# A selective scan whose diagonals of B are built one stage earlier and loaded from DRAM

## The chip, the cores and the metric

The kernel runs on one core of one Trainium2 chip. Its metric is device time in microseconds (us) of one execution. TensorE (PE) does the matmuls; a load of its weights is listed apart (PEld). VectorE (DVE), ScalarE (ACT) and GpSimd (POOL) do the elementwise work. SyncE's queue (SP) issues nearly all transfers. The granted clock of TensorE stands in the profile as a share of full speed: 1.00 is its level of 2.4 GHz, 0.50 its level of 1.2 GHz.

## The reference, cut to what matters

Input `x` is 2 x 2048 x 256. After a layer norm come a Mamba block (512 inner channels, 16 states), then an attention block and a block of four experts. The change touches only the first:

```python
xz = xn @ in_proj_w.T + in_proj_b; x_in, z = split(xz)
xc = silu(causal_conv4(x_in))
Bmat, Cmat = split(xc @ x_proj_w.T + x_proj_b)            # 16 states each
delta = clip(softplus(xc @ dt_proj_w.T + dt_proj_b), 1e-4, 10)
def step(h, t):                                           # 2048 steps, h is 512 x 16
    dA = exp(clip(delta_t * A, -10, 0))
    h = dA * h + delta_t * B_t * x_t
    if t % 16 == 15: h = h * min(1, 10 / norm(h))
    y_t = sum_n(C_t * h) + D * x_t
```

## The kernel before

The program is a row of phases, and each ends before the next begins. Two of them matter here.

**`projections`** goes over the sequence in four blocks of 512 steps (index i), and inside a block over the two batches (b). On VectorE a block begins with `inputs(i, 0)` and `inputs(i, 1)`: for each of four groups of 128 channels it adds the bias (L351, reads PSUM), and makes the convolution of width four with one `tensor_scalar` (L354) and three `scalar_tensor_tensor` (L358). The L358 read two tensors of SBUF, `pj_xin` and `pj_cv`. Behind them stand the softplus of delta, its clip (L382), and `ux = delta * xc` (L385, two tensors of SBUF). PE turns `ux` and B to steps on partitions. Each is then stored as a sum of three bf16 parts: ACT writes the first (L425) and the second (L432), VectorE the rests (L393), and POOL the third part, `rests` for `ux` (L201, four per batch) and one instruction for B (L208). POOL does nothing else in this phase. At the end of a block it has done `rests(i, 0)`; `rests(i, 1)` follows in the next block, and after the loop for the last one. SP stores the parts of B to `scr_bt` (L245) and those of ux to `scr_ut` (L225).

**`selective_scan`** goes over 16 blocks of 128 steps (k), and in each over 16 turns h: chunk h // 2 of 16 steps, batch h % 2. So there are 256 turns. Its parts in turn s:

- ACT makes exp(delta * A) for the next block, 64 activations (L696) spread over turns 2 to 13 by `EXPS_AT`. The first of them waits until PE has summed the previous block's chunks, since it overwrites them.
- VectorE puts the carried and rescaled state into the head of the chunk (L741), clips the exponentials of the next turn (L748, 128x1024), reduces the squares for the norm (L752) and runs the recurrence itself, a `tensor_tensor_scan` (L777, 128x1088). In turns 0, 5, 8 and 13 it also copies finished sums out of PSUM (L737).
- PE makes the inputs delta * B * x of turn s + 1: `feed` multiplies `sc_ut` (the parts of ux, stacked six high) with `sc_diag`, six matmuls (L634). `sc_diag` is B on the diagonal of a 16 x 17 mask. Then it adds up C * h over the 16 states for chunks that are done, `sums` (L650), 9 or 10 in a turn and none in turns 0 and 8.
- POOL multiplies the finished chunk with C (L821), and then builds `sc_diag` of turn s + 3: mask times `sc_bt` (L806, 96x272 bf16). Twice in a block it then also clears the heads of four chunks with a memset (L831).
- ACT squares the last state of the chunk (L707), and makes the scale of the norm from its sum (L712, L717). L717 waits until the `feed` of turn s + 2 is done.

The engines are ordered by semaphores that are written out by hand. POOL's multiplication of turn s waits for the clip of turn s + 2, so it starts together with the scan of turn s + 1.

Of the kernel before, what the change touches and what calls it, by code (L numbers as in the profile page):

```python
# [8 lines left out]
BF16 = mybir.dt.bfloat16  # L9
ALU = mybir.AluOpType  # L10
# [3 lines left out]
P = 128  # L14
# [6 lines left out]
BLK = 512  # L21
# [126 lines left out]
def projections(nc, alloc, w, xn_t, ident, scr):  # L148
# [21 lines left out]
    b_rest = sb("pj_b_rest", [P, SUB, NS])  # L170
    ps_x = [ps(f"pj_ps_x{j}", [P, BLK]) for j in range(2)]
# [16 lines left out]
    ct_first = sem("pj_ct_first")  # L188
# [3 lines left out]
    late_loads = [(w_bc, w["bc_w"]), (b_bc, w["bc_b"]), (w_dt, w["dt_w"]), (b_dt, w["dt_b"])]  # L192
    with nc.Block() as block:

        @block.gpsimd
        def _(pool):
            def rests(i, b):
                for a in range(SUB):
                    n = (i * B + b) * SUB + a
                    pool.wait_ge(u_mid, n + 1)  # L200
                    pool.tensor_tensor(ut[b][:, a, 2], u_rest[a % 2][:], ut[b][:, a, 1], ALU.subtract).then_inc(u_lo, 1)  # L201

            def turn(i, first):
# [5 lines left out]
                rests(i, 0)  # L209

            turn(0, True)
            with pool.Fori(1, NB) as i:
                turn(i, False)
            rests(NB - 1, 1)

        @block.sync
        def _(sp):
# [10 lines left out]
            def turn(i, first):  # L228
                for b in range(B):
                    sp.wait_ge(z_out, i * M2 + MI * (b + 1) + 1)  # L230
                    store("zs", zs[b], i, b, act_stored[b])
                    sp.wait_ge(xc_done, i * M2 + MI * (b + 1))
                    store("xc", xc[b], i, b, act_stored[b])
                    if b == 0 and not first:
                        sp.wait_ge(dl_done, (i - 1) * M2 + 2 * MI)
                        store("dl", dl[1], i - 1, 1, dl_stored[1])
                if not first:
                    store_ut(i - 1, 1)
                for b in range(B):
# [3 lines left out]
                    sp.wait_ge(b_lo, i * B + b + 1)  # L243
                    for part in range(3):
                        sp.dma_start(scr["bt"][part, b, bass.ds(i * BLK, BLK), :].rearrange("(a p) n -> p a n", p=P),  # L245
                                     bt[b][:, :, part]).then_inc(bc_stored[b], 16)
# [247 lines left out]
def selective_scan(nc, alloc, w, scr):  # L494
# [8 lines left out]
    mask = sb("sc_mask", [6 * CH, W1], BF16)  # L503
# [25 lines left out]
    IN_U, IN_B = 6 * B * 16, 6 * B * 16  # L529
# [14 lines left out]
    with nc.Block() as block:  # L544

        @block.sync
        def _(sp):
# [4 lines left out]
            def load_b(k, q):  # L552
                for j, (_, part) in enumerate(KCUT):
                    for b in range(B):
                        sp.dma_start(bt[q][j * CH:(j + 1) * CH, :, b, :],
                                     scr["bt"][part, b, bass.ds(k * TB, TB), :].rearrange("(c t) n -> t c n", t=CH))\
                          .then_inc(in_b[q], 16)

            def load_u(k, v):
                for j, (part, _) in enumerate(KCUT):  # L560
                    for b in range(B):
# [13 lines left out]
            def turn(k, u, m, first, last):  # L575
# [30 lines left out]
            load_b(1, 1)  # L606
# [15 lines left out]
        def _(pe):  # L622
            def feed(k, u, m, h):

                v, c, b = h // NC_, h // 2, h % 2
                s = k * NH2 + h
# [45 lines left out]
            pe.wait_ge(consts, 48)  # L672
# [11 lines left out]
        def _(act):  # L684
# [37 lines left out]
            act.wait_ge(consts, 48)  # L722
# [75 lines left out]
        def _(pool):  # L798
            def diagonal(k, u, m, h):

                s = k * NH2 + h
                if h == 0:
                    pool.wait_ge(in_b[u], IN_B * (m + 1))
                if not (isinstance(k, int) and k == 0 and h < 4):
                    pool.wait_ge(fed, s - 3)
                pool.tensor_tensor(diag[h % 4][:], mask[:].unsqueeze(1).broadcast_to([6 * CH, NS, W1]),  # L806
                                   bt[u][:, h // 2, h % 2, :].unsqueeze(2).broadcast_to([6 * CH, NS, W1]), ALU.mult)\
                    .then_inc(diag_done, 1)
# [1088 lines left out]
def program(nc, a, out):  # L1897
    with ExitStack() as ctx:
# [8 lines left out]
        def phase(step, *args):  # L1907

            with ExitStack() as own:
# [17 lines left out]
               + [("ut", (3, B, L, DI), BF16), ("bt", (3, B, L, NS), BF16)]  # L1927
# [27 lines left out]
def host_layouts(inputs):  # L1955
# [15 lines left out]
    a["mask"] = np.ascontiguousarray(np.tile(np.eye(CH, W1, 1), (6, 1)).astype(mybir.dt.np(BF16)))  # L1971
# [47 lines left out]
```

## Time and profile before

| | before |
|---|---|
| median of three runs | 3482.77 us (3479.32 to 3483.91) |
| the profiled execution's own time | 3486.39 us |
| its span, first to last instruction | 3484.7 us |
| around the span | 1.7 us |
| VectorE's 256 scans start | 438.2 to 1366.8 us |

The profile lists busy time by group of instructions, and idle time ahead of each group with what ended it. A duration includes the time for which an instruction has been started and cannot go on: two rows of the same instruction with different lengths tell such a stall.

### The profile page before, as it was taken

The numbers are of one execution on the slowest core, as the hardware profiler recorded it, in microseconds if no ns is written. First come the engines' busy times: TensorE is split into PE (matmuls) and PEld (weight loads), VectorE is DVE, ScalarE is ACT, GpSimd is POOL, SyncE is SP. The second block draws the span as 40 slices with busy tenths as digits, with TensorE's granted clock in tenths as the row PEclk, the third lists the DMA queues.
The fourth block names the chain that finished last, engine by engine and source line by source line (L and its number), as shares of the span: only waits on it lengthen the run. The fifth ranks groups of instructions, "written<-read, shape, count | busy, mean of one in ns | idle before, by whom it ended". The sixth has DMA issues, their size and how long they took to land. (4 is left out here: it accounts for less than half of the span.)

```text
span 3484.7 us, 50911 instructions
## 1 busy us (share of the span) xinstructions
PE 2553.6 (73%) x14867; PEld 1517.7 (44%) x14955; DVE 2246.1 (64%) x3649; ACT 1620.4 (47%) x3281; POOL 1364.5 (39%) x1064
## 2 busy tenths in 40 slices
PE   6888347777777777435753999899899997438994
PEld 3333136776676677333320333333333332435662
DVE  6555289999999997264444777677677772431222
ACT  3333557666767661122210566566566666301220
POOL 0111168888888885552550121221221222240003
PEclk9999669999999999767875999999999998758997
DMA  3333345454545442721333010110110100341013
GB/s 123 111 110 110 89 73 87 82 85 79 85 82 85 79 79 42 263 84 67 111 103 91 9 33 25 55 33 25 55 33 25 54 5 5 111 160 39 32 33 109
DMA packets 362446, 258.07 MB, mean 74 GB/s; under 512 B 196288, under 2 KB 317504, under 8 KB 361376
## 3 DMA queue, kind: packets, MB, share of 16 engines
q1 hardware_dynamic: 353424, 238.74, 27.2%
q0 software_dynamic: 8848, 17.18, 1.6%
q8 instruction: 87, 1.43, 0.2%
q14 instruction: 87, 0.71, 0.1%
HBM read 166.32 MB, written 89.53 MB: 73 GB/s over the span
## 5 line engine op out<-in xcount | busy, mean ns | idle before, releaser
L1458 DVE TENSOR_REDUCE at_pmx<-at_p 128x1 f32<-128x512 f32 (+3 forms) x1280 | 725.4, 607 | 300.7 <-PE at_p L1314 148.9
L1437 ACT ACTIVATE at_p<-at_p 128x1024 f32<-128x1024 f32 (+3 forms) x640 | 543.7, 893 | 272.0 <-PE at_p L1380 148.0
L821 POOL TENSOR_TENSOR sc_ring<-sc_ring,sc_ct 128x1024 f32<-128x1024 f32 x256 | 560.2, 2188 | 213.8 <-DVE sc_ring L748 212.8
L777 DVE TENSOR_TENSOR_SCAN sc_ring<-sc_ring,sc_inp 128x1088 f32<-128x1088 f32 x256 | 615.7, 2405 | 0.0
L650 PE MATMUL sc_py<-sc_ring,sc_ident 128*128 128x128 f32 x4096 | 559.5, 294 | 3.1 <-POOL sc_ring L821 3.1
L1314 PE MATMUL at_p<-at_k,at_q 96*128 96x512 bf16 (+3 forms) x1280 | 432.0, 366 | 149.5 <-DMA at_v<-scr_v 74.9
L650 PEld LDWEIGHTS sc_py<-sc_ring,sc_ident 128*128 128x128 f32 x4096 | 522.2, 205 | 3.9 <-POOL sc_ring L821 3.3
L696 ACT ACTIVATE sc_ring<-sc_dl,sc_decay 128x256 f32<-128x256 f32 x1024 | 446.1, 499 | 24.4 <-DMA sc_dl<-scr_dl 18.6
L634 PE MATMUL sc_inp<-sc_diag,sc_ut 96*128 96x272 bf16 (+4 forms) x1536 | 183.2, 257 | 293.4 <-POOL sc_diag L806 219.5
L1294 POOL TENSOR_TENSOR at_first<-at_ob,at_rec 128x512 f32<-128x512 f32 x32 | 40.7, 1271 | 816.1 <-ACT at_rec L1420 816.1
L1314 PEld LDWEIGHTS at_p<-at_k,at_q 96*128 96x128 bf16 x1280 | 115.7, 97 | 541.6 <-DVE at_pmx L1458 418.3
L1376 PE MATMUL at_p<-at_q,at_k 128*128 128x512 bf16 (+3 forms) x1193 | 337.1, 348 | 14.8 <-ACT at_p L1437 9.7
L1337 PE MATMUL at_po<-at_p,at_v 128*32 128x512 f32 (+3 forms) x2560 | 301.4, 543 | 0.0
L634 PEld LDWEIGHTS sc_inp<-sc_diag,sc_ut 96*128 96x128 bf16 x1536 | 123.1, 103 | 350.7 <-POOL sc_diag L806 173.5
L748 DVE TENSOR_SCALAR sc_ring<-sc_ring 128x1024 f32<-128x1024 f32 x256 | 241.2, 943 | 27.2 <-ACT sc_ring L696 27.2
L806 POOL TENSOR_TENSOR sc_diag<-sc_mask,sc_bt 96x272 bf16<-96x272 bf16 x256 | 167.0, 653 | 19.0 <-DMA sc_bt<-scr_bt 19.0
L1376 PEld LDWEIGHTS at_p<-at_q,at_k 128*128 128x128 bf16 x1280 | 116.5, 98 | 106.9 <-ACT at_p L1437 45.2
L1871 DVE TENSOR_TENSOR ex_hid<-ex_ph,ex_b 128x512 f32<-128x512 f32 x70 | 48.4, 691 | 159.8 <-PE ex_ph L1735 159.8
L1704 POOL DMA_INDIRECT ex_back<-scr_chosen,ex_slot x32 | 30.4, 950 | 302.0 <-DMA scr_chosen<-ex_ys 292.5
L707 ACT ACTIVATE sc_sq<-sc_ring 128x64 f32<-128x64 f32 x256 | 78.8, 308 | 136.2 <-DVE sc_ring L777 126.6
L712 ACT ACTIVATE sc_lg<-sc_ss,sc_tiny 128x4 f32<-128x4 f32 x256 | 75.7, 296 | 141.3 <-DVE sc_ss L752 140.4
L1735 PE MATMUL ex_ph<-ex_w,ex_ht 128*128 x280 | 129.0, 604 | 1.3 <-ACT ex_ht L1783 0.9
(229 smaller groups left out, 3606.6 us busy)
## 6 DMA issues: line engine op xcount, KB each, us to landing
sc_ct<-scr_ct SPq DMA_DIRECT2D x64, 512.0 KB, 17.2
sc_ut<-scr_ut SPq DMA_DIRECT2D x384, 64.0 KB, 3.3
scr_ut<-pj_ut SPq DMA_DIRECT2D x24, 512.0 KB, 4.0
scr_zs<-pj_zs SPq DMA_DIRECT2D x8, 1024.0 KB, 4.5
scr_xc<-pj_xc SPq DMA_DIRECT2D x8, 1024.0 KB, 5.0
scr_dl<-pj_dl SPq DMA_DIRECT2D x8, 1024.0 KB, 4.5
sc_dl<-scr_dl SPq DMA_DIRECT2D x16, 512.0 KB, 20.6
scr_ys<-sc_ys SPq DMA_DIRECT2D x16, 512.0 KB, 17.8
```

Of the source, the lines that this page charges most:

```text
L634: mm = pe.matmul(inp[b][:, x:y], ut[v][:, c % (NC_ // 2), b, d * P:(d + 1) * P], diag[h % 4][:].rearrange("p n w -> p (n w)")[:, x - lo:y ...
L650: mm = pe.matmul(out[:, d % 2, :, half * 4:half * 4 + 4, :], ident[:], g.rearrange("p c b t -> p b c t"), start=n == 0, stop=n == NS - 1)
L696: act.activation(ring_v[:, u * NC_:(u + 1) * NC_, :, x, 1:], dl[u][:, d].rearrange("p b (c t) -> p c b t", t=CH), ACT.Exp, scale=decay[:, ...
L748: dve.tensor_scalar(own, own, DA_MIN, None, ALU.max).then_inc(clip_done, 1)
L777: dve.tensor_tensor_scan(flat, flat, inp[b][:, 0:WS], 0.0, ALU.mult, ALU.add).then_inc(scan_done, 1)
L806: pool.tensor_tensor(diag[h % 4][:], mask[:].unsqueeze(1).broadcast_to([6 * CH, NS, W1]), bt[u][:, h // 2, h % 2, :].unsqueeze(2).broadcas ...
L821: pool.tensor_tensor(g, g, own, ALU.mult).then_inc(c_done, 1)
L1314: last = pe.matmul(p1[j % 2][:, 0:width], qs[p][j][0:6 * HD, q0:q0 + P], ks[p][j][0:6 * HD, kc * BLK:kc * BLK + width], start=True, stop=k ...
L1337: last = pe.matmul(po[32 * j:32 * j + 32, dk * P:], vs[p][:, kt, j, :], pt[n % 2][:, j, dk * P:], start=kt == 0, stop=n == last_of[qb])
L1376: last = pe.matmul(p2[s][:, j % 2, dk * P:], ks[p][j][:, kt * P:(kt + 1) * P], qs[p][j][:, qb * BLK + dk * P:(qb + 1) * BLK], start=True, ...
L1437: act.activation(pt[n % 2][:, 2 * s:2 * s + 2, dk * P:], p2[s][:, :, dk * P:], ACT.Exp, scale=float(HD) ** -0.5).then_inc(e_done, 1)
L1458: dve.tensor_reduce(pmx[:, qb % 2, a, j, kc:kc + 1], p1[j % 2][:, 0:width], AX.X, ALU.max)\
```

## The change

The diagonals are built in `projections`, on POOL, 128 steps at a time (steps on partitions) for each of the three parts of B: eight instructions of 128 x 48 x 17 elements in a block of 512 steps, behind `rests(i, 0)`. SP stores them (`scr_dg`, rows of 544 bytes instead of the 32 bytes of `scr_bt`), at the end of its block. In the scan SP loads `sc_diag` with `sc_ut`, 24 transfers of a half block in place of 12, and the 12 loads of `sc_bt` a block are gone. POOL is left with the multiplications and the memsets, PE no longer waits for `diag_done`. The clip stays one VectorE instruction of 1024 elements.

```diff
     def diagonals(i, b):                                   # new, POOL, projections
+        pool.wait_ge(b_lo, i * B + b + 1)
+        for a in range(SUB):
+            pool.tensor_tensor(dg[b][:, a], mask[:].unsqueeze(1).broadcast_to([P, 3 * NS, W1]),
+                               bt[b][:, a].rearrange("p s n -> p (s n)").unsqueeze(2)
+                               .broadcast_to([P, 3 * NS, W1]), ALU.mult).then_inc(dg_done, 1)
 ...
                 rests(i, 0)
-
+                for b in range(B):
+                    diagonals(i, b)
 ...
                 store_ut(i, 0)
+                for b in range(B):
+                    sp.wait_ge(dg_done, (i * B + b + 1) * SUB)
+                    for part in range(3):
+                        sp.dma_start(scr["dg"][part, b, bass.ds(i * BLK, BLK), :].rearrange("(a p) n -> p a n", p=P),
+                                     dg[b][:, :, part * NS:(part + 1) * NS, :].rearrange("p a n w -> p a (n w)"))\
+                          .then_inc(bc_stored[b], 16)
 ...
+                        sp.dma_start(diag[v][j * CH:(j + 1) * CH, :, b, :],
+                                     scr["dg"][other, b, bass.ds(k * TB + v * (TB // 2), TB // 2), :]
+                                     .rearrange("(c t) n -> t c n", t=CH)).then_inc(in_u[v], 16)
                         sp.dma_start(ut[v][j * CH:(j + 1) * CH, :, b, :],
 ...
             def feed(k, u, m, h):
-                pe.wait_ge(diag_done, s + 1)
-                                       diag[h % 4][:].rearrange("p n w -> p (n w)")[:, x - lo:y - lo],
+                                       diag[v][:, c % (NC_ // 2), b, x - lo:y - lo],
 ...
             def turn(k, u, m, first, last):                # POOL, scan
+                    zero = h in (4, 10) and not first and not last
+                    if zero:
+                        pool.wait_ge(y_mm, (k - 1) * 8 + 4 * (h // NC_ + 1))
                     pool.wait_ge(scan_done, s + 1)
 ...
                     pool.tensor_tensor(g, g, own, ALU.mult).then_inc(c_done, 1)
-                    if h + 3 < NH2:
-                        diagonal(k, u, m, h + 3)
-                    elif not last:
-                        diagonal(k + 1, 1 - u, m + u, h + 3 - NH2)
                     if zero:
```

POOL's order in the first block of the projections, before (`pj_bt` is B's third part, `pj_ut` that of ux):

```order
L208 TENSOR_TENSOR pj_bt<-pj_b_rest,pj_bt 128x4x16 x2
L201 TENSOR_TENSOR pj_ut<-pj_u_rest,pj_ut 128x512 x4
L212 UNCONDITIONAL_BRANCH
L212 ISA
L201 TENSOR_TENSOR pj_ut<-pj_u_rest,pj_ut 128x512
```

And in the changed kernel (`pj_dg` are the new diagonals):

```order
L217 TENSOR_TENSOR pj_bt<-pj_b_rest,pj_bt 128x4x16 x2
L203 TENSOR_TENSOR pj_ut<-pj_u_rest,pj_ut 128x512 x4
L208 TENSOR_TENSOR pj_dg<-pj_mask,pj_bt 128x816 x8
L224 UNCONDITIONAL_BRANCH
L224 ISA
L203 TENSOR_TENSOR pj_ut<-pj_u_rest,pj_ut 128x512
```

Eight instructions without a wait between them now stand between the last rest of batch 0 and the first rest of batch 1, in the loop and behind its last block alike.

POOL's order in the scan's second block, around the memset, before:

```order
L806 TENSOR_TENSOR sc_diag<-sc_mask,sc_bt 96x272
L821 TENSOR_TENSOR sc_ring<-sc_ring,sc_ct 128x64x16
L806 TENSOR_TENSOR sc_diag<-sc_mask,sc_bt 96x272
L831 MEMSET sc_ring 128x512
L821 TENSOR_TENSOR sc_ring<-sc_ring,sc_ct 128x64x16
```

And in the changed kernel:

```order
L813 TENSOR_TENSOR sc_ring<-sc_ring,sc_ct 128x64x16 x21
L816 MEMSET sc_ring 128x512
L813 TENSOR_TENSOR sc_ring<-sc_ring,sc_ct 128x64x16 x6
L816 MEMSET sc_ring 128x512
L813 TENSOR_TENSOR sc_ring<-sc_ring,sc_ct 128x64x16 x5
```

The memset now stands straight behind a multiplication; everything else between the multiplications is gone.

## Rows read from the trace of the kernel before

**Rows 1.** Windows: inputs of a projection block, its middle, the scan, 4 us of it

```profile
core 0: us, PE busy (x) PEld busy (x) DVE busy (x) ACT busy (x) POOL busy (x), PEclk, DMA share, GB/s
209.00:243.00 34.00, 29.26 (x69) 12.73 (x67) 32.09 (x49) 11.20 (x17) 1.04 (x1) 0.94 0.41 146
251.00:290.00 39.00, 34.33 (x91) 14.62 (x89) 10.78 (x18) 10.95 (x22) 0.71 (x1) 1.00 0.22 70
438.00:1370.00 932.00, 680.93 (x5492) 623.96 (x5492) 910.85 (x1083) 583.08 (x1727) 739.11 (x537) 0.90 0.48 79
...
743.00:747.00 4.00, 4.00 (x22) 3.90 (x21) 4.00 (x6) 1.08 (x4) 3.32 (x3) 0.50 0.50 85
```

**Rows 2.** Groups by line: times, busy us, mean ns, idle before

```profile
L748 DVE TENSOR_SCALAR sc_ring<-sc_ring 128x1024 f32<-128x1024 f32 x256 | 241.2, 943 | 27.2 <-ACT sc_ring L696 27.2
L752 DVE TENSOR_REDUCE sc_ss<-sc_sq 128x4 f32<-128x64 f32 x256 | 53.0, 207 | 7.0 <-ACT sc_sq L707 7.0
L806 POOL TENSOR_TENSOR sc_diag<-sc_mask,sc_bt 96x272 bf16<-96x272 bf16 x256 | 167.0, 653 | 19.0 <-DMA sc_bt<-scr_bt 19.0
L821 POOL TENSOR_TENSOR sc_ring<-sc_ring,sc_ct 128x1024 f32<-128x1024 f32 x256 | 560.2, 2188 | 213.8 <-DVE sc_ring L748 212.8 <-DVE sc_ring L777 0.9
```

**Rows 3.** Timeline of one turn of the scan: start us, length us

```profile
904.92 2.40 DVE L777 TENSOR_TENSOR_SCAN sc_ring<-sc_ring,sc_inp 128x1088 f32<-128x1088 f32 x1
904.95 2.19 POOL L821 TENSOR_TENSOR sc_ring<-sc_ring,sc_ct 128x1024 f32<-128x1024 f32 x1 [0.63 <-DVE sc_ring L748]
907.10 0.65 POOL L806 TENSOR_TENSOR sc_diag<-sc_mask,sc_bt 96x272 bf16<-96x272 bf16 x1
907.40 0.90 DVE L748 TENSOR_SCALAR sc_ring<-sc_ring 128x1024 f32<-128x1024 f32 x1
908.35 2.40 DVE L777 TENSOR_TENSOR_SCAN sc_ring<-sc_ring,sc_inp 128x1088 f32<-128x1088 f32 x1
```

**Rows 4.** Timeline: a clip beside no POOL instruction; one beside diagonal and memset

```profile
756.67 0.68 DVE L748 TENSOR_SCALAR sc_ring<-sc_ring 128x1024 f32<-128x1024 f32 x1
...
759.58 0.65 POOL L806 TENSOR_TENSOR sc_diag<-sc_mask,sc_bt 96x272 bf16<-96x272 bf16 x1
759.88 1.85 DVE L748 TENSOR_SCALAR sc_ring<-sc_ring 128x1024 f32<-128x1024 f32 x1
760.18 1.00 POOL L831 MEMSET sc_ring<- 128x512 f32 x1
```

**Rows 5.** Timeline: sums at full pace, then block 5's turns 1 to 3

```profile
904.87 2.26 PE L650 MATMUL sc_py<-sc_ring,sc_ident 128*128 128x128 f32 x18
...
743.38 4.19 PE L650 MATMUL sc_py<-sc_ring,sc_ident 128*128 128x128 f32 x18
750.36 0.52 ACT L696 ACTIVATE sc_ring<-sc_dl,sc_decay 128x256 f32<-128x256 f32 x1 [1.17 <-PE sc_py L650]
753.72 0.22 DVE L752 TENSOR_REDUCE sc_ss<-sc_sq 128x4 f32<-128x64 f32 x1 [0.48 <-ACT sc_sq L707]
```

**Rows 6.** Waits up to 1600 us: waiting <- waited for, us, times, longest

```profile
DVE sc_ss L752 <- ACT sc_sq L707: 7.0, 12, 1.3
```

**Rows 7.** Timeline of the scan's start: SP issues, and who waits

```profile
407.90 5.86 SPq L555 DMA_DIRECT2D sc_bt<-scr_bt  x12
413.80 5.58 SPq L562 DMA_DIRECT2D sc_ut<-scr_ut  x12
446.81 7.35 SPq L549 DMA_DIRECT2D sc_dl<-scr_dl  x1
...
463.72 0.52 ACT L696 ACTIVATE sc_ring<-sc_dl,sc_decay 128x256 f32<-128x256 f32 x1 [16.22 <-DMA sc_dl<-scr_dl]
```

**Rows 8.** Timeline of the projections where one block follows another

```profile
296.50 1.16 POOL L201 TENSOR_TENSOR pj_ut<-pj_u_rest,pj_ut 128x512 bf16<-128x512 f32 x1 [0.42 <-ACT pj_ut L432]
297.04 0.91 DVE L354 TENSOR_SCALAR pj_cv<-pj_xin,pj_w_cv,pj_b_cv 128x512 f32<-128x512 f32 x1
297.98 2.33 DVE L358 SCALAR_TENSOR_TENSOR pj_cv<-pj_xin,pj_w_cv,pj_cv 128x512 f32<-128x512 f32 x3
301.00 0.55 DVE L354 TENSOR_SCALAR pj_cv<-pj_xin,pj_w_cv,pj_b_cv 128x512 f32<-128x512 f32 x1
```

**Rows 9.** Timeline of the phase behind the scan: four products, alone and beside POOL

```profile
1441.26 2.74 DVE L926 SCALAR_TENSOR_TENSOR bt_y<-bt_yx,bt_skip,bt_y 128x512 f32<-128x512 f32 x4 [11.79 <-DMA bt_yz<-scr_zs]
...
1450.89 4.83 DVE L926 SCALAR_TENSOR_TENSOR bt_y<-bt_yx,bt_skip,bt_y 128x512 f32<-128x512 f32 x4 [5.56 <-DMA bt_yz<-scr_zs]
1451.12 2.73 POOL L909 TENSOR_TENSOR bt_xw<-bt_xh,bt_b 128x1024 f32<-128x1024 f32 x1 [0.23 <-POOL bt_x_beta L904]
```

**Rows 10.** Timeline of the projections' end

```profile
382.73 1.59 POOL L201 TENSOR_TENSOR pj_ut<-pj_u_rest,pj_ut 128x512 bf16<-128x512 f32 x1 [0.43 <-ACT pj_ut L432]
385.24 0.42 DVE L382 TENSOR_SCALAR pj_dl<-pj_dl 128x512 f32<-128x512 f32 x1
390.78 1.16 POOL L201 TENSOR_TENSOR pj_ut<-pj_u_rest,pj_ut 128x512 bf16<-128x512 f32 x1 [6.46 <-ACT pj_ut L432]
395.13 1.15 POOL L201 TENSOR_TENSOR pj_ut<-pj_u_rest,pj_ut 128x512 bf16<-128x512 f32 x1 [0.42 <-ACT pj_ut L432]
```

More of the change, by code:

```diff
@@ L170, in projections @@
     b_rest = sb("pj_b_rest", [P, SUB, NS])
+    dg = [sb(f"pj_dg{b}", [P, SUB, 3 * NS, W1], BF16) for b in range(B)]
+    mask = sb("pj_mask", [P, W1], BF16)
     ps_x = [ps(f"pj_ps_x{j}", [P, BLK]) for j in range(2)]
@@ L191, in projections @@
     loads = [(w_in, w["in_w"]), (b_in, w["in_b"]), (w_cv, w["cv_w"]), (b_cv, w["cv_b"])]
-    late_loads = [(w_bc, w["bc_w"]), (b_bc, w["bc_b"]), (w_dt, w["dt_w"]), (b_dt, w["dt_b"])]
+    late_loads = [(w_bc, w["bc_w"]), (b_bc, w["bc_b"]), (w_dt, w["dt_w"]), (b_dt, w["dt_b"]), (mask, w["mask"])]
     with nc.Block() as block:
@@ L201, in rests, with diagonals @@
                     pool.tensor_tensor(ut[b][:, a, 2], u_rest[a % 2][:], ut[b][:, a, 1], ALU.subtract).then_inc(u_lo, 1)
+            def diagonals(i, b):
+                pool.wait_ge(b_lo, i * B + b + 1)
[3 more added lines that the diff above has]
+                                       .broadcast_to([P, 3 * NS, W1]), ALU.mult).then_inc(dg_done, 1)
             def turn(i, first):
@@ L242, in turn @@
                       .then_inc(bc_stored[b], 16)
[L243 to L246, printed above, removed]
                     if b == 0:
@@ L502, in selective_scan @@
     tiny = sb("sc_tiny", [P, 1])
-    mask = sb("sc_mask", [6 * CH, W1], BF16)
     ident = sb("sc_ident", [P, P])
@@ L506, in selective_scan @@
     ut = [sb(f"sc_ut{v}", [6 * CH, NC_ // 2, B, DI], BF16) for v in range(2)]
-    bt = [sb(f"sc_bt{q}", [6 * CH, NC_, B, NS], BF16) for q in range(2)]
+    diag = [sb(f"sc_diag{v}", [6 * CH, NC_ // 2, B, NS * W1], BF16) for v in range(2)]
     ct = [sb(f"sc_ct{v}", [P, B, NS, TB // 2]) for v in range(2)]
-    diag = [sb(f"sc_diag{j}", [6 * CH, NS, W1], BF16) for j in range(4)]
     ys = [sb(f"sc_ys{q}", [P, MI, B, TB]) for q in range(2)]
@@ L521, in selective_scan @@
     consts, a_done, cleared, zero_done = (sem(f"sc_{n}") for n in "consts a cleared zeroed".split())
-    in_d, in_b = ([sem(f"sc_in_{n}{q}") for q in range(2)] for n in "db")
+    in_d = [sem(f"sc_in_d{q}") for q in range(2)]
     in_u, in_c = ([sem(f"sc_in_{n}{q}") for q in range(2)] for n in "uc")
-    diag_done, fed, scan_done, head_done = (sem(f"sc_{n}") for n in "diag fed scan head".split())
+    fed, scan_done, head_done = (sem(f"sc_{n}") for n in "fed scan head".split())
     sq_done, ss_done, lg_done, scl_done = (sem(f"sc_{n}") for n in "sq ss lg scl".split())
@@ L550, in load_d, with load_u @@
                   .then_inc(in_d[q], 16)
-            def load_b(k, q):
-                for j, (_, part) in enumerate(KCUT):
+            def load_u(k, v):
+                for j, (part, other) in enumerate(KCUT):
                     for b in range(B):
[L555 to L561, printed above, removed]
+                        sp.dma_start(diag[v][j * CH:(j + 1) * CH, :, b, :],
+                                     scr["dg"][other, b, bass.ds(k * TB + v * (TB // 2), TB // 2), :]
+                                     .rearrange("(c t) n -> t c n", t=CH)).then_inc(in_u[v], 16)
                         sp.dma_start(ut[v][j * CH:(j + 1) * CH, :, b, :],
@@ L670, in turn @@
                         sums(k, u, 0, done, done + SUMS_AT[h])
-            pe.wait_ge(consts, 48)
+            pe.wait_ge(consts, 32)
             feed(0, 0, 0, 0)
@@ L798, in _ @@
         def _(pool):
[L799 to L808, printed above, removed]
             def turn(k, u, m, first, last):
@@ L831, in turn @@
                         pool.memset(ring_v[:, at:at + 4, :, :, 0], 0.0).then_inc(zero_done, 1)
-            pool.wait_ge(consts, 48)
-            for h in range(3):
-                diagonal(0, 0, 0, h)
             turns(pool, turn)
@@ L1970, in host_layouts @@
     a["skip"] = cols(g("L0_attn_D"), MI)
-    a["mask"] = np.ascontiguousarray(np.tile(np.eye(CH, W1, 1), (6, 1)).astype(mybir.dt.np(BF16)))
+    a["mask"] = np.ascontiguousarray(np.tile(np.eye(CH, W1, 1), (P // CH, 1)).astype(mybir.dt.np(BF16)))
     wide = lambda v: np.ascontiguousarray(np.broadcast_to(v, (P,) + v.shape))
```

19 lines of the change are left out of this document (5 added, 14 removed).

## The prediction

> **What bounds the kernel now.** I read the windows first, then the groups by line, then the timeline where an engine's stall ends another's. In the scan VectorE is busy 910.9 of 932 us [rows 1]. Each microsecond that a turn loses on VectorE is a microsecond of the kernel, 256 times over. POOL is busy 739 us there, but it matters only through what it does to VectorE. In the projections two engines take turns. While the inputs of a block are made VectorE is busy 32.1 of 34 us, and POOL 1.0; in the middle of a block PE is, 34.3 of 39 [rows 1]. So POOL looks free in the projections, and is exactly where VectorE is not.
>
> The reader should look at lengths of the same instruction. The clip L748 has a mean of 943 ns [rows 2], but it takes 0.68 us beside no POOL instruction, 0.90 beside the end of a diagonal, 1.85 beside a diagonal and a memset [rows 3, 4]. The arithmetic is that of a wait. At 907.40 the diagonal has 0.35 us to go (907.10 + 0.65 = 907.75), and the clip ends at 908.30, 0.55 after it. At 759.88 the clip ends at 761.73, 0.55 after the memset's end at 761.18. So the clip stands still until POOL is done, and then needs 0.55 us of its 0.68.
>
> **The scan, what it gains.** Diagonals gone, a normal clip costs 0.68. There are 256 clips, 28 of them beside a memset (two in each of 14 blocks). The memset moves forward: it starts behind the multiplication, 2.22 us after the scan's start (904.95 + 2.19, less 904.92), ends at 3.22, and the clip, which starts at 2.48 (907.40 - 904.92), ends 0.55 later, at 3.77. That is a clip of 1.29 us. Sum: 228 x 0.68 + 28 x 1.29 = 155.0 + 36.1 = 191.1 us, against 241.2 [rows 2]. Gain 50.1 us. From this I take 1 us for the first three turns, which run into a wait anyhow (below), and 3 us for memsets that today stand beside a wait of VectorE, a choice. Left: 46 us.
>
> The turn then lasts 3.43 - 0.22 = 3.21 us (908.35 - 904.92 = 3.43 today). The multiplication fits: 2.22 of 2.40 us of the scan.
>
> **The scan, what is late next.** ACT and PE. Eighteen matmuls of the sums take 2.26 us, and 4.19 in some stretches, where PE is at the lower of its levels, granted 0.50 for 1.00 [rows 1, 5]. The first exponential of the block then waits for them until 750.36, five more follow, and the square behind them comes late, so that VectorE's reduction waits 0.48 us [rows 5]. In all it waits 7.0 us in 12 waits, the longest, 1.3, at the scan's start [rows 6]. This chain hangs on PE, not on the clip. PE starts some 0.4 us earlier without the wait for a diagonal, VectorE is there 4 x 0.22 = 0.9 us earlier after four turns, so about 0.6 us is given back each time: 11 x 0.6 = 7 us. Bounds: 0 (PE denser, fewer slow stretches), and 21 us if all 32 half blocks did so (32 x 0.66).
>
> **The scan's start.** Block 1's exponentials wait for `sc_dl` until 463.7 [rows 7]; four turns have run by then. In SP's order the 12 loads of B fall away (5.86 us), 12 of the diagonal come ahead of the first `sc_ut` (5.58), which is even, and 12 more come ahead of the second, which nothing offsets: 5.6 us at that pace, less the mask's load, about 5 us later [rows 7]. I take 4.5; below it is 0, if these issues hide in the ring's back pressure, above it 9. In the steady state SP issues 48 + 6 transfers a block for 36 + 6, some 5.6 us more of 55, and the diagonals' loads take the place of `sc_bt`'s in front of the second half; I cost that at nothing. What hides it is that a half's loads are issued eight turns, over 25 us, ahead of use.
>
> Scan together: 46 - 7 - 4.5 = 34.5 us gained.
>
> **The projections, the price of a diagonal.** 128 x 816 is not in the trace. POOL takes 1.16 us for 512 elements (L201 [rows 8]) and 2.19 for 1024 (L821 [rows 2]), 2.01 ns an element; 816 give 1.16 + 0.61 = 1.77 us. The same line at 272 gives 0.67, measured 0.653 in bf16 [rows 2], so the type does not matter much. Bounds: 1.65 (816 at 2.0 ns and nothing fixed) and 1.96 (three times 0.653). Eight in a row are 14.2 us, 32 of them 57 us of POOL.
>
> **What they hold up.** They start as soon as `rests(i, 0)` ends, which is where VectorE begins the next block's inputs. At 297.04 L354 took 0.91 us for 0.55, ending 0.29 after POOL's end at 297.66 [rows 8]. That is the clip's wait again. And L358, three of the four instructions that follow, have two SBUF inputs. Such an instruction is not seen beside POOL in the projections; the nearest row is L926 behind the scan, the same operation and size: four took 2.74 us alone, 4.83 where one POOL addition came between [rows 9]. So they stand still too. (The Trainium skill, SBUF — State Buffer, "Who interferes with whom", has the rule for both kinds: an instruction in a two-port mode, or with two SBUF inputs, and a GpSimd instruction that reads SBUF lock each other out whole. These rows agree.)
>
> Who goes first when eight POOL instructions stand in a row? In the memset row a clip had been waiting since 759.88, yet the memset went at 760.18, right behind the diagonal, and took its undisturbed 1.00 us [rows 4]. So POOL kept the way from one instruction to the next. I take that: L354 waits for all eight. At 297.66 + 14.2 + 0.29 it would end 14.2 us later than today. VectorE has no idle time in these 34 us to absorb it, and PE, two groups ahead, waits with it. Three block borders: 3 x 14.2 = 42.6 us.
>
> **The projections' end.** `rests(3, 0)` end at 384.32 [rows 10]; diagonals till 398.5. The clip at 385.24, normally over at 385.66, ends at 398.8, 13.1 us late; behind it stand ux, PE's turn and the last rests, which today go from 390.78 to 396.28 [rows 10]. The phase ends 13.1 us later. Even with no contention at all the last rests queue on POOL behind the diagonals: 398.5 + 5.5 = 404.0, 7.7 us late. SP stores ux behind the diagonals' stores, which are issued before and do not add. Together 42.6 + 13.1 = 55.7 us lost.
>
> **Sum.** 55.7 - 34.5 = 21 us slower. Against the profiled execution's 3486.4 us that is 3507.6; it ran 3.6 us above the median of 3482.8, so for the median I say 3504.
>
> **Rivals.**
> - *They alternate.* In [rows 9] POOL, having waited since 1451.12, went in between VectorE's first and second L926: the waiting engine got its turn. If each diagonal lets one VectorE instruction through, eight diagonals pass within two groups of channels, L351 twice runs beside one (2 x 0.75), and each waiting instruction has its start behind it, 2 x 0.27 for L354, 6 x 0.15 for L358 (a choice between 0.13, the clip's 0.68 - 0.55, and L354's). 14.2 - 1.5 - 0.5 - 0.9 = 11.3 us a border. At the end POOL's own row is stretched by about 2 us: first rest at 400.5, last one over at 406.0, 9.7 late. Lost 43.6, net 9 slower: 3492. (The same page says that whoever starts first holds the pair for that whole instruction; read so, a waiting VectorE instruction is ahead of a diagonal that has not started, and 3492 follows. The memset row speaks against it.)
> - *PE and ACT become the scan's bound*, in every half block: the gain shrinks by 32 x 0.66 - 7 = 14 us. 3518. For it: ACT is busy 583 of 932 us on the mean [rows 1], but its 64 exponentials a block stand in 12 of 16 turns. Against: turns with copies or a memset are longer and let it catch up.
> - *Faster.* Only two-port instructions wait, and only for the diagonal under way. Then L354 loses at most 1.77 + 0.29 - 0.55 = 1.5 us, 0.6 on average, four times a border: 2.5 each, 7.5 in all, and 7.7 at the end. 15 lost, 19 net gained: 3463. It decides as soon as a border costs less than (34.5 - 13) / 3 = 7 us. [Rows 9] speak against it.
> - *The clip does not get shorter*, since something else than the diagonal stretches it. Then only the loss stays, 60 us: 3543. [Rows 3, 4] leave hardly room.
>
> **Chances.** POOL keeps the way 0.46, they alternate 0.28, PE and ACT bound 0.12, faster case 0.07, clip unchanged 0.02, 0.05 for smaller diagonals or a larger scan gain that bring it near zero. The range 3486 to 3517 holds the first two with their bounds (a diagonal of 1.65 or 1.96 us moves the sum by -4 or +6, the start of the scan by 4.5, the given-back part by 7) and half of the third. A measurement of this kernel tells 0.2%, 7 us, from no change. Slower by more than that: 0.46 + 0.12 + 0.02 and 0.20 of the second's 0.28, 0.80. Within it: the other 0.08 and 0.04 of the last, 0.12. Faster: 0.07 + 0.01 = 0.08.
>
> **What would show it.** Right: L748 near 0.75 us on the mean and its idle POOL neighbour; scan starts 3.2 us apart; an L354 at each of the three block borders of about 14.5 us, L358 at 0.75; the last ux rest of the projections some 55 us later than 396.3; the scan, first to last, about 35 us shorter than 928.6. Wrong: L358 of 2.0 to 2.5 us at the borders means they alternate; none of them long means the faster case; a reduction L752 with over 20 us of idle ahead of it means ACT has become the bound; and a diagonal of 2.5 us instead of 1.8 would put the time 23 us higher, above the range.

## The result, and the profile after

| | before | after |
|---|---|---|
| median | 3482.74 us (3479.32 to 3483.91) | 3560.68 us (3557.90 to 3566.94) |
| ratio, 95% interval | | 1.0228 (1.0210 to 1.0246) |
| span of the profiled execution | 3484.7 us | 3559.0 us |
| the last rest of the projections begins | 395.1 us | 429.0 us |
| first scan, last scan | 438.2, 1366.8 us | 474.3, 1444.1 us |

The change costs 2.3%. The spans differ by 74.3 us, in four pieces: the projections +33.9, the way to the first scan +2.2, the 256 turns 969.8 us for 928.6 or +41.2, and what lies behind -3.0. The prediction had +55.7 for the first and -34.5 for the scan. So the projections cost less than forecast, and the scan, which should have gained, lost.

Windows of the scan and of the same 4 us as in [rows 1]:

```profile
core 0: us, PE busy (x) PEld busy (x) DVE busy (x) ACT busy (x) POOL busy (x), PEclk, DMA share, GB/s
466.00:1432.00 966.00, 703.75 (x5407) 648.96 (x5407) 924.67 (x1070) 587.27 (x1733) 585.42 (x278) 0.86 0.56 90
743.00:747.00 4.00, 2.53 (x24) 2.31 (x22) 4.00 (x4) 2.17 (x8) 3.37 (x2) 1.00 0.42 70
```

POOL lost its diagonals, 739 us to 585, and yet VectorE is busy longer, 924.7 us for 910.9 (in windows of 966 and 932 us). The groups by line (busy us, mean ns, idle ahead of it), to be held against [rows 2], say where:

```profile
L813 POOL TENSOR_TENSOR sc_ring<-sc_ring,sc_ct 128x1024 f32<-128x1024 f32 x256 | 575.2, 2258 | 418.0 <-DVE sc_ring L748 229.2 <-DMA sc_ct<-scr_ct 174.4 <-DVE sc_ring L777 14.4
L748 DVE TENSOR_SCALAR sc_ring<-sc_ring 128x1024 f32<-128x1024 f32 x256 | 270.0, 1055 | 28.5 <-ACT sc_ring L696 28.5
```

The clip has a mean of 1055 ns, for 943, and there is a wait that was not there: POOL's multiplication waits 174.4 us for `sc_ct`, in 26 waits of up to 10.1 us. A turn on its own is what was forecast:

```profile
789.92 2.42 DVE L777 TENSOR_TENSOR_SCAN sc_ring<-sc_ring,sc_inp 128x1088 f32<-128x1088 f32 x1
792.40 0.69 DVE L748 TENSOR_SCALAR sc_ring<-sc_ring 128x1024 f32<-128x1024 f32 x1
793.13 2.42 DVE L777 TENSOR_TENSOR_SCAN sc_ring<-sc_ring,sc_inp 128x1088 f32<-128x1088 f32 x1
```

That is 3.21 us a turn and 0.69 for the clip. But where POOL has waited for C, it makes up for its delay with multiplications in a row, and the clip runs into those (timeline, each instruction by itself, two places):

```profile
644.64 2.18 POOL L813 TENSOR_TENSOR sc_ring<-sc_ring,sc_ct 128x1024 f32<-128x1024 f32 x1
645.17 3.14 DVE L748 TENSOR_SCALAR sc_ring<-sc_ring 128x1024 f32<-128x1024 f32 x1
646.76 1.00 POOL L816 MEMSET sc_ring<- 128x512 f32 x1
...
794.50 2.18 POOL L813 TENSOR_TENSOR sc_ring<-sc_ring,sc_ct 128x1024 f32<-128x1024 f32 x1 [5.58 <-DMA sc_ct<-scr_ct]
795.67 1.55 DVE L748 TENSOR_SCALAR sc_ring<-sc_ring 128x1024 f32<-128x1024 f32 x1
796.64 2.64 POOL L813 TENSOR_TENSOR sc_ring<-sc_ring,sc_ct 128x1024 f32<-128x1024 f32 x1
```

At 796.68 the clip gets in between two multiplications, and the second is 0.45 us longer for it. At 646.82 it doesn't: the memset goes ahead, and the clip takes 3.14 us. A late transfer so shows up as busy time of VectorE: 71 clips take over 1 us, for 28 in the kernel before.

Why is `sc_ct` late? SP's queue before, one block of 16 turns and the next block's first issue (start, us; a row is the time for which issues hold the queue):

```profile
789.92 5.71 SPq L555 DMA_DIRECT2D sc_bt<-scr_bt  x12
795.93 5.64 SPq L562 DMA_DIRECT2D sc_ut<-scr_ut  x12
801.76 3.98 SPq L568 DMA_DIRECT2D sc_ct<-scr_ct  x2
806.43 8.57 SPq L549 DMA_DIRECT2D sc_dl<-scr_dl  x1
818.38 6.68 SPq L562 DMA_DIRECT2D sc_ut<-scr_ut  x12
828.44 4.08 SPq L568 DMA_DIRECT2D sc_ct<-scr_ct  x2
832.79 9.77 SPq L572 DMA_DIRECT2D scr_ys<-sc_ys  x1
847.26 3.02 SPq L555 DMA_DIRECT2D sc_bt<-scr_bt  x6
```

And after (where lines are left out stand the other 22 loads of a half, 0.32 to 0.38 us long, one about every 0.48):

```profile
787.79 3.36 SPq L567 DMA_DIRECT2D sc_diag<-scr_dg  x1
791.34 0.33 SPq L570 DMA_DIRECT2D sc_ut<-scr_ut  x1
...
802.52 5.68 SPq L576 DMA_DIRECT2D sc_ct<-scr_ct  x2
808.48 10.41 SPq L561 DMA_DIRECT2D sc_dl<-scr_dl  x1
819.14 3.77 SPq L567 DMA_DIRECT2D sc_diag<-scr_dg  x1
823.09 0.33 SPq L570 DMA_DIRECT2D sc_ut<-scr_ut  x1
...
834.38 4.21 SPq L576 DMA_DIRECT2D sc_ct<-scr_ct  x2
838.83 8.47 SPq L580 DMA_DIRECT2D scr_ys<-sc_ys  x1
847.59 4.46 SPq L567 DMA_DIRECT2D sc_diag<-scr_dg  x1
```

Before, the queue has gaps (815.00 to 818.38, 842.56 to 847.26). After, it has none. The single transfers of delta and ys hold it for 8.5 to 10.4 us here, and the first load behind them for 3.4 to 4.5. From 787.79 to 847.59, one block, it goes without a stop for 59.8 us. If the queue can't go faster, a block cannot be shorter; the experiments put that to the test.

The projections, where one block follows another, to be held against [rows 8]:

```profile
314.95 1.59 POOL L208 TENSOR_TENSOR pj_dg<-pj_mask,pj_bt 128x816 bf16<-128x816 bf16 x1
315.01 1.82 DVE L368 TENSOR_SCALAR pj_cv<-pj_xin,pj_w_cv,pj_b_cv 128x512 f32<-128x512 f32 x1
316.51 1.77 POOL L208 TENSOR_TENSOR pj_dg<-pj_mask,pj_bt 128x816 bf16<-128x816 bf16 x1
316.87 5.98 DVE L372 SCALAR_TENSOR_TENSOR pj_cv<-pj_xin,pj_w_cv,pj_cv 128x512 f32<-128x512 f32 x3
318.25 2.04 POOL L208 TENSOR_TENSOR pj_dg<-pj_mask,pj_bt 128x816 bf16<-128x816 bf16 x1
323.54 1.04 DVE L368 TENSOR_SCALAR pj_cv<-pj_xin,pj_w_cv,pj_b_cv 128x512 f32<-128x512 f32 x1
324.62 5.97 DVE L372 SCALAR_TENSOR_TENSOR pj_cv<-pj_xin,pj_w_cv,pj_cv 128x512 f32<-128x512 f32 x3
331.87 2.33 DVE L372 SCALAR_TENSOR_TENSOR pj_cv<-pj_xin,pj_w_cv,pj_cv 128x512 f32<-128x512 f32 x3
```

Every VectorE instruction waits for one diagonal and then goes ahead of the next: the two engines alternate, 2 us an instruction. Against the lengths undisturbed (0.55 and 2.33) the first two groups of channels lose 1.27 + 3.65 + 0.49 + 3.64 = 9.1 us; the third has its 2.33 again. From one block's inputs to the next (for the last, to their end) VectorE's delay against the kernel before grows by 7.9, 8.5 and 8.7 us at the three borders. And the end, against [rows 10]:

```profile
410.92 14.37 POOL L208 TENSOR_TENSOR pj_dg<-pj_mask,pj_bt 128x816 bf16<-128x816 bf16 x8
411.27 1.97 DVE L399 TENSOR_TENSOR pj_ux<-pj_dl,pj_xc 128x512 f32<-128x512 f32 x1
413.17 1.81 DVE L396 TENSOR_SCALAR pj_dl<-pj_dl 128x512 f32<-128x512 f32 x1
425.25 2.26 POOL L203 TENSOR_TENSOR pj_ut<-pj_u_rest,pj_ut 128x512 bf16<-128x512 f32 x2
427.93 2.27 POOL L203 TENSOR_TENSOR pj_ut<-pj_u_rest,pj_ut 128x512 bf16<-128x512 f32 x2 [0.42 <-ACT pj_ut L446]
```

### The profile page after: what moved, and what is told of

Read it like the earlier page. It is cut to its first block and busy times, and to the rows that moved or that the text cites. A ratio compares the mean times of both kernels' runs of the same rounds, so it can differ in the third digit from the quotient of the medians.

```text
span 3559.0 us, 51067 instructions
## 1 busy us (share of the span) xinstructions
PE 2605.1 (73%) x14954; PEld 1557.0 (44%) x14955; DVE 2305.2 (65%) x3649; ACT 1619.4 (46%) x3281; POOL 1281.3 (36%) x840
## 5 line engine op out<-in xcount | busy, mean ns | idle before, releaser
L813 POOL TENSOR_TENSOR sc_ring<-sc_ring,sc_ct 128x1024 f32<-128x1024 f32 x256 | 575.2, 2258 | 418.0 <-DVE sc_ring L748 229.2
L650 PE MATMUL sc_py<-sc_ring,sc_ident 128*128 128x128 f32 x4096 | 594.5, 306 | 4.9 <-POOL sc_ring L813 4.9
L650 PEld LDWEIGHTS sc_py<-sc_ring,sc_ident 128*128 128x128 f32 x4096 | 556.3, 217 | 6.0 <-POOL sc_ring L813 5.1
L1358 PE MATMUL at_p<-at_q,at_k 128*128 128x512 bf16 (+3 forms) x1280 | 357.4, 350 | 10.8 <-ACT at_p L1419 9.9
L748 DVE TENSOR_SCALAR sc_ring<-sc_ring 128x1024 f32<-128x1024 f32 x256 | 270.0, 1055 | 28.5 <-ACT sc_ring L696 28.5
L1735 PE MATMUL ex_py<-x,ex_hid_t 128*128 x560 | 126.8, 379 | 0.9 <-ACT ex_hid_t L1772 0.9
## 6 DMA issues: line engine op xcount, KB each, us to landing
sc_ct<-scr_ct SPq DMA_DIRECT2D x64, 512.0 KB, 17.3
```

The costliest lines, as they stand in the source:

```text
L650: mm = pe.matmul(out[:, d % 2, :, half * 4:half * 4 + 4, :], ident[:], g.rearrange("p c b t -> p b c t"), start=n == 0, stop=n == NS - 1)
L748: dve.tensor_scalar(own, own, DA_MIN, None, ALU.max).then_inc(clip_done, 1)
L813: pool.tensor_tensor(g, g, own, ALU.mult).then_inc(c_done, 1)
L1358: last = pe.matmul(p2[s][:, j % 2, dk * P:], ks[p][j][:, kt * P:(kt + 1) * P], qs[p][j][:, qb * BLK + dk * P:(qb + 1) * BLK], start=True, ...
```

## The experiments

My theory after the result: the scan is held by the time for which SP's queue is taken in a block, that is by the number of issues plus what the short runs of the broadcast of C add to the issues behind them. The rival: bandwidth or the DMA engines, whose share rose from 0.48 to 0.56. For the times that follow I give, beside the whole, the queue's busy time in a block of 16 turns, worked out from all of its rows between 600 and 1200 us (gaps under 0.6 us counted as busy), and the length of that block. Where the stretch is cut moves both by up to 0.6 us. The kernel before was timed again beside each group of runs (3482.7 to 3490.6 us), so kernels are compared by the ratio.

| kernel | loads a block | queue busy, us | block, us | ratio to before (95%) |
|---|---|---|---|---|
| before | 36 | 48.9 | 57.2 | 1 |
| changed | 48 | 60.4 | 60.7 | 1.0228 (1.0210 to 1.0246) |
| diagonals loaded once | 24 | 42.1 | 54.6 | 0.9974 (0.9964 to 0.9984) |
| loads merged | 24 | 41.8 | 54.7 | 0.9944 (0.9927 to 0.9960) |
| C in windows | 48 | 27.3 | 54.6 | 0.9912 (0.9895 to 0.9928) |
| before + 24 small | 60 | 65.4 | 65.7 | 1.0398 (1.0378 to 1.0417) |
| before + 24 wide | 60 | 65.4 | 65.8 | 1.0401 (1.0383 to 1.0418) |
| before, C in windows | 36 | 21.0 | 57.4 | 0.9958 (0.9943 to 0.9973) |
| three edits together | 24 | 14.9 | 54.6 | 0.9842 (0.9826 to 0.9859) |

Where the queue is busy for the whole block, it is the block's length. Where it isn't, the block is 57.3 us with diagonals on POOL and 54.6 without.

**1. The changed kernel with the diagonals of the first block loaded, and no others.**

```diff
+                        if isinstance(k, int) and k == 0:
                             sp.dma_start(diag[v][j * CH:(j + 1) * CH, :, b, :], ...).then_inc(in_g, 16)
```

> The changed kernel with the diagonals loaded for the scan's first block alone (later blocks multiply with old diagonals, so the values differ; all instructions of the compute engines stay). Theory Q: in the changed scan SyncE's queue is never idle, some 60 us for a block of 128 steps, and everything waits for it; without the 24 loads of a block the queue needs about 48 us, VectorE is the bound again at about 52.5 us a block, the scan (first to last scan instruction, 969.8 us in the changed kernel) falls to 845 to 880 us and the kernel to 3440 to 3470 us. POOL no longer waits for C. Rival E: ScalarE and TensorE bound the shorter turn; then the scan stays above 920 us and L752 waits long for L707.

PE waits once, ahead of its first `feed`, for all diagonals that are loaded.

Measured: 3480.29 us. The scan lasts 874.0 us for 969.8, and no multiplication waits for C. The whole is 10 us above the range I had written, since the first `feed` now waits for the diagonals of both halves, 58.8 us, and the scan starts 11.5 us later. The diagonals' loads cost the scan 96 us, all of its loss and more.

**2. The diagonals made where VectorE is idle in the projections.**

```diff
                 for b in range(B):
                     ...                                   # third part of B
+                    if b == 0:
+                        diagonals(i, 0)
                 rests(i, 0)
-                for b in range(B):
-                    diagonals(i, b)
```

`diagonals(i, 1)` follow `rests(i, 1)`, in the last block they stand ahead of them, and their stores move with them.

> The changed kernel with the diagonals of batch 0 built right behind B's third part and those of batch 1 behind the last rest of ux in the next block, both while TensorE makes delta and VectorE is mostly idle; in the last block those of batch 1 stand ahead of the last rests. Theory P: the three borders cost 9.1 us each (L368 and L372 waiting for one diagonal each) and the end about 6.6 us; all but 2 to 5 us of these 34 go, the kernel falls to about 3530 us (3525 to 3537). Rival: the loss in the projections is the extra stores and the queue; then it stays above 3550.

Measured: 3538.96 us, 2 above the range; ratio 1.0145 (1.0128 to 1.0162). The first scan is at 445.7 us for 474.3, so 28.6 of the 36.1 us lost ahead of it come back. The scan lasts 975.1 us for 969.8, and POOL waits 186.7 us for C. So the two losses are separate.

**3. The same bytes in half the transfers**: the scratch of ux and of the diagonals has the batch inside the step, and one load takes both.

```diff
-                    for b in range(B):
-                        sp.dma_start(diag[v][j * CH:(j + 1) * CH, :, b, :], ...)
+                    sp.dma_start(diag[v][j * CH:(j + 1) * CH].rearrange("t c b n -> t c (b n)"), ...)
```

> The changed kernel with both batches side by side in the scratch arrays of ux and of the diagonals, so that 12 loads of twice the length fetch a half block in place of 24; same bytes, half the descriptors. Theory Q, count of issues: 24 issues of about 0.5 us less a block take the queue from 60 to about 48 us, below VectorE's 52.5: scan 845 to 885 us, kernel 3440 to 3475. Rival B: what holds the queue is the bytes that the transfers still have to move; then the scan stays above 940 us and the kernel above 3530.

Measured: 3470.22 us. The scan lasts 874.9 us, no wait for C. Windows from 466 to 1300 us, of the changed kernel and of this one:

```profile
466.00:1300.00 834.00, 601.32 (x4624) 554.56 (x4624) 794.98 (x918) 519.29 (x1526) 505.58 (x241) 0.86 0.57 90
```

```profile
466.00:1300.00 834.00, 636.12 (x5136) 580.83 (x5137) 802.15 (x1015) 578.26 (x1701) 547.32 (x267) 0.89 0.68 100
```

The DMA engines' share is higher, 0.68 for 0.57, and so are the bytes a second, and the scan is 95 us shorter. The rival, bandwidth or the DMA engines, falls with this run. Issues and rows are both halved in it, so it does not tell these two apart.

**4. C in windows**: the scratch of C is kept as windows of 64 steps, so that the broadcast reads one run of 4096 bytes a partition and not 16 of 256. The stores of C in the projections follow that order. The 48 loads stay.

```diff
-                    sp.dma_start(ct[v][:, b], scr["ct"][b, :, bass.ds(k * TB + v * (TB // 2) + CH - 1, TB // 2)]
-                                 .unsqueeze(0).broadcast_to([P, NS, TB // 2])).then_inc(in_c[v], 16)
+                    sp.dma_start(ct[v][:, b].rearrange("p n t -> p (n t)"),
+                                 scr["ct"][b, bass.ds(k * 2 + v, 1)].rearrange("w n t -> w (n t)")
+                                 .broadcast_to([P, NS * (TB // 2)])).then_inc(in_c[v], 16)
```

> The changed kernel with C laid out in DRAM by windows of 64 steps, so that each partition of a load of C reads one run of 4096 bytes instead of 16 of 256. Theory C: the queue's long issues (10 us for delta, 9 us for the store of y, 5 us for C, 3 to 4 us for the first load behind them) are waits for C's 2048 short runs to drain; with them gone the queue needs under 40 us a block and the scan falls to 845 to 880 us, kernel 3440 to 3475, although there are still 48 loads. Rival: the count of issues alone fills the queue; then it gains at most the 10 us a block of C's own issues and the long issues of delta and y stay.

Measured: 3458.51 us, scan 865.5 us. SP's queue in the same place as above:

```profile
805.12 0.89 SPq L582 DMA_DIRECT2D sc_ct<-scr_ct  x2
812.21 0.62 SPq L567 DMA_DIRECT2D sc_dl<-scr_dl  x1
```

Delta's issue took 10.41 us behind the short runs and takes 0.62 behind the long ones, with the same transfer of its own; ys's, which follows C's at once (833.31), takes 0.65 for 8.47. So those long issues come of what is ahead of them in the queue; that they are a wait for it to empty is my reading, as no row shows the queue's filling. C lands 5.0 us after its issue (median) for 17.3. (The Trainium skill, DMA: Bandwidth & Descriptors, "Specifications", puts the smallest transfer for full rate at 512 bytes. The 256-byte runs here lie below it and these numbers agree; the number of runs falls with their length, and no run parts the two.) The scan's stall at its fifth turn, which waited for delta, is gone as well, 3.2 us for 24.7.

**5 and 6. The kernel before with 24 more loads a block**, once of rows of 32 bytes, once of 544.

```diff
+                        sp.dma_start(more_in[v][j * CH:(j + 1) * CH, :, b, :],
+                                     scr["ut"][part, b, bass.ds(k * TB + v * (TB // 2), TB // 2), 0:16]
+                                     .rearrange("(c t) n -> t c n", t=CH)).then_inc(in_u[v], 16)
```

> The kernel before with 24 more loads a block of 64 turns half on SyncE's queue: beside each of its 24 loads of the inputs one more, of 32-byte rows of the same scratch into a tile that nothing reads. If what made the scan longer is the count of transfers on that one queue, it goes here too, with next to no bytes: the queue of before is busy for 47.8 of a block's 57.8 us, 24 more at 0.47 make 59.1, so a block takes 59 to 61 us, GpSimd's multiplies wait for sc_ct, and the time is 3505 to 3540. If the bytes did it (the share of the DMA engines went from .48 to .56), nothing happens here: 3475 to 3495 and no wait for sc_ct. The loads of the first half add 24 x 0.47 = up to 11 us ahead of the scan's first turn in either case if they are not hidden there.

> As the run before, but the 24 added loads have rows of 544 bytes, those of the changed kernel's diagonals. If the count of transfers on SyncE's queue decides, this is within 0.3% of the run with 32-byte rows. If bytes count beside it, it is slower than that one by more than 0.5%.

Measured: 3625.18 and 3624.66 us. POOL waits 168.9 us for C in the first. Seventeen times the bytes change nothing; the number of transfers does it. Each brings 64 rows, but the rows are not what an issue by itself takes its time for: with C in windows (experiment 4) delta's single issue has 1024 rows of 512 bytes and took 0.62 us, and one of 64 rows takes 0.32 to 0.38. But the size was far beyond my 3505 to 3540. I had added 24 x 0.47 to 47.8 us and got 59; the block is 65.7. SP's queue of the first of them:

```profile
936.67 5.87 SPq L572 DMA_DIRECT2D sc_ct<-scr_ct  x2
942.81 10.51 SPq L550 DMA_DIRECT2D sc_dl<-scr_dl  x1
953.57 4.43 SPq L563 DMA_DIRECT2D sc_more<-scr_ut  x1
```

The delay goes on behind delta's and ys's issue, and takes 4 us more each of the load that comes next. In the kernel before the gaps stand in that place (815.00, 842.56), and most of it costs nothing.

**7. The kernel before with C in windows.**

> The kernel before with the scratch of C kept in windows of 64 steps, so that the broadcast load of C reads 4096 bytes in one run and not 16 of 256. If the long issues on SyncE's queue (C 4.0, delta 8.6, ys 9.8 us) come of the 8192 short runs a block, they fall below 1 us here too, and the queue is busy for under 25 us of a block. The time then falls only by what waited for that queue in the kernel before: the stall at the fifth turn, 18.8 us, less the 3.2 of a turn, so 3467 to 3476. If the short runs also slow down the clip or TensorE, it falls by more, under 3460, and the gain of the changed kernel with the same C (3458.5) is then not the diagonals' at all.

Measured: 3472.22 us, scan 913.7 us for 928.6. As expected, only the fifth turn's stall goes. So the other 48 us between this scan and that of experiment 4 are the diagonals'.

**8. All three edits together** (2, 3 and 4).

> The changed kernel with three edits together: the diagonals where GpSimd is idle in the projections, the loads of both batches merged (24 a block in place of 48), and C in windows. If the three act apart: the scan starts about 28 us earlier (474.6 to 446) and lasts 860 to 866 us as with C in windows alone, since its turns are at 3.21 us there and no transfer is waited for: 3458.5 less 28 is 3430, range 3422 to 3440. If the earlier stores or the transfers of the diagonals during the projections collide with something (the rival), the scan starts at 455 or later and the time is over 3440.

Measured: 3431.21 us, against 3485.52 of the kernel before on the same chip, and 41 us under experiment 7. The line of the scan (instances, shortest, median and longest ns, first and last start):

```profile
L790 DVE TENSOR_TENSOR_SCAN sc_ring<-sc_ring,sc_inp x256: 2398/2409/2431, 446.4 to 1310.4; 128x1088 f32<-128x1088 f32 x128
```

The scan lasts 864.0 us. The edits add up, and this kernel is faster than both the kernel before and the changed one.

**9 and 10. Who goes first between two POOL instructions?** In the kernel before, the memset behind the diagonal [rows 4] is replaced, first by a multiplication with 0, which reads SBUF, then by a subtraction from itself, which has two inputs.

```diff
-                        pool.memset(ring_v[:, at:at + 4, :, :, 0], 0.0).then_inc(zero_done, 1)
+                        pool.tensor_scalar(ring_v[:, at:at + 4, :, :, 0], ring_v[:, at:at + 4, :, :, 0], 0.0, None, ALU.mult).then_inc(zero_done, 1)
```

> The kernel before with one edit: where GpSimd sets the first column of the next four steps to zero with a memset, which reads nothing, it multiplies that column by 0, which reads and writes SBUF, in the same place behind the diagonal. If VectorE and GpSimd change places after every instruction that reads SBUF, as they do at the borders of the projections in the changed kernel, and the memset was the exception, the clip that waits behind the diagonal (1.85 us in 27 turns) now goes between the two: about 0.9 us, the zeroing longer by 0.6 or so, and a gain of 10 to 25 us less what the late multiply behind it costs the next clip: 3463 to 3478. If GpSimd keeps the way as long as it has an instruction ready, whatever its kind (what the prediction took), the clip stays at 1.8 to 1.9 us and the time at 3480 to 3490.

> The kernel before, with the first column of the next four steps set to zero by subtracting it from itself, a GpSimd operation with two inputs as its multiplies are. In the traces so far a waiting clip gets in between two GpSimd multiplies that follow each other (the second is then 0.45 us longer), and does not get in where the next one is a memset or the multiply by a constant (clip 3.31, that operation 2.44 us). If it is the two inputs of the next operation that let VectorE in, the clip is about 1.0 us in those 27 turns and the subtraction is lengthened by 0.45. If it is something else, for example that the operations wait for semaphores or work on the column, the clip waits for the whole of the subtraction: 0.3 + its time + 0.68, so 1.9 us or more. The time depends on how long the subtraction itself is, which no row shows: 3465 to 3490 if it is near 1 us and the clip gets in, up to 3550 if it is near 2.4 us and does not.

Measured: 3549.05 us, ratio 1.0184 (1.0162 to 1.0206), and 3491.49 us, ratio 1.0020 (1.0010 to 1.0030). Timeline of the first of them:

```profile
780.02 0.65 POOL L806 TENSOR_TENSOR sc_diag<-sc_mask,sc_bt 96x272 bf16<-96x272 bf16 x1
780.33 3.31 DVE L748 TENSOR_SCALAR sc_ring<-sc_ring 128x1024 f32<-128x1024 f32 x1
780.64 2.44 POOL L831 TENSOR_SCALAR sc_ring<-sc_ring 128x512 f32<-128x512 f32 x1
```

And of the second:

```profile
645.32 1.95 DVE L748 TENSOR_SCALAR sc_ring<-sc_ring 128x1024 f32<-128x1024 f32 x1
645.63 1.10 POOL L831 TENSOR_TENSOR sc_ring<-sc_ring 128x512 f32<-128x512 f32 x1
```

The clip stands still in both until POOL's second instruction is over. Both of my ideas fell: neither reading nor a second input is enough to let VectorE in. The first time lies outside both ranges I had written, since this multiplication takes 2.44 us for the memset's 1.00; the clips are 35 us longer for it, of 61 by which the scan grew, and the other 26 I did not follow.

The same clip does get in where the scan's diagonal comes straight behind a late multiplication. That stands 45 and 49 times in the traces of experiments 5 and 6. In this row the clip has waited since 452.65, and the diagonal behind it takes 1.09 us for 0.65:

```profile
452.98 1.09 POOL L810 TENSOR_TENSOR sc_diag<-sc_mask,sc_bt 96x272 bf16<-96x272 bf16 x1
```

## Why the prediction was wrong

The direction was right and the time was not: 3504 against 3560.7, above the range. Two steps missed, in opposite directions, and the larger one decides. The direction was luck: with the queue's loss taken away (experiment 3) the changed kernel has a ratio of 0.9944, faster than the kernel before and not slower.

**The step that failed** is SP in the steady state: "48 + 6 transfers a block for 36 + 6, some 5.6 us more of 55", of which it says "I cost that at nothing", hidden because a half's loads are issued eight turns ahead. That reason speaks of how late a transfer may be, not of how many the queue can take. The rows above give what was to be added: 48.9 us of issue in a block, 12 x 0.48 = 5.8 more, 54.7, and the block that the shorter turns allow is 54.6. There was no room left even by this sum, and it leaves out the delay behind delta and ys, which had fallen into the gaps; measured are 60.4 of 60.7 us. Experiments 1, 3 and 4 each take away one part (the diagonals' loads, half of the issues, the short runs), and each gives back 95 to 104 us of the scan; 5 and 6 bring the loss to a kernel without the change. No rival of the prediction was this one.

**They alternate, so POOL does not keep the way.** The prediction took one row, a memset behind a diagonal, for the rule. At the borders the other rival's mechanism is what the rows show: 7.9, 8.5 and 8.7 us for 14.2 (that rival had 11.3), and 7.2 at the end for 13.1 (that rival had 9.7); another 1.6 us stand ahead of the first border and were not followed. The term is 33.9 for 55.7. This error of 22 us hid part of the other. That rival's own 3492 is further off, as it has the same step on SP. (The Trainium skill, SBUF — State Buffer, "Who interferes with whom", lets whoever issues first hold the pair for its whole instruction. The diagonals and the multiplications in a row agree, with 2.04 us where 1.59 stands alone; the memset at 646.76, which started while a clip of 645.17 was waiting, does not, and there the rows decide.)

**The smaller terms.** The turn is 3.21 us and the clip 0.68, as forecast. A diagonal alone is 1.59 us for 1.77, just below its lower bound of 1.65. The memset's clip, where POOL is not late, is 1.23, for 1.29. The fifth turn's stall grew by 5.9 us, for 4.5.

**The gain of the scan** can be read in experiment 3, whose queue has gaps: 928.6 - 874.9 = 53.7 us. Its clip and its reduction by line, against [rows 2]:

```profile
L747 DVE TENSOR_SCALAR sc_ring<-sc_ring 128x1024 f32<-128x1024 f32 x256 | 187.1, 731 | 29.0 <-ACT sc_ring L695 29.0
L751 DVE TENSOR_REDUCE sc_ss<-sc_sq 128x4 f32<-128x64 f32 x256 | 53.9, 210 | 15.9 <-ACT sc_sq L706 15.9
```

The clips are 241.2 - 187.1 = 54.1 us shorter (50.1 forecast), the fifth turn 18.8 - 11.8 = 7.0, and VectorE's reduction waits 15.9 us for ACT, for 7.0 [rows 6], which gives back 8.9 (7 forecast). That makes 52.2. So ACT and PE did become a little more of a limit and never the bound. The gain is above the 34.5 forecast in experiments 1, 3 and 4, in each of which the transfers get through.

## What to carry to other kernels

Before a transfer is called hidden, add up for how long the queue is taken in one pass of the loop, long issues and the gaps behind them included, and hold it against the length of the pass after the gain; being early hides lateness, not a full queue. An engine's late transfer may show only as longer instructions of another engine, so look for the partner of each stretched instruction. If the queue is full, make fewer transfers, or find which one's short runs hold it.

## What was not expected of the hardware

- One transfer's issue can hold SP's queue for 10.41 us, and what decides is the transfer ahead of it: behind two broadcasts of 256-byte runs 8.5 to 10.5 us in the rows shown, behind the same bytes in runs of 4096 bytes 0.6.
- A clip waiting on VectorE got in between two POOL multiplications in a row (26 times in the changed kernel) and between a multiplication and a diagonal (experiments 5 and 6), as VectorE's instructions did between two diagonals of the projections. It did not get in ahead of a memset (646.76), nor ahead of the two operations on the same column that read SBUF (experiments 9 and 10). So it was shut out just where POOL's next instruction worked on that column. Why stays open; the column's stride was not varied.
- On POOL, 128x512 elements of that column took 1.00 us as a memset, 1.10 as a subtraction of two tensors, and 2.44 as a multiplication by a constant.
